# A new split of late expert weights and of outputs over the batches, with the transposes of a shared tile placed inside the next up group

### What does this kernel compute?

```python
x = x + attn(layernorm(x))          # 16 query heads, 4 key heads of 32, RoPE, causal softmax, output weights
x = x + 0.6 * sigmoid(si[:, :, None] + sj[:, None, :] + b) + 0.4 * layernorm(x)   # si, sj from ctx
h = layernorm(x)
# each token takes its two best of 8 experts by softmax(h @ gate_w.T), weights renormalised
moe = sum over experts e of cw[e] * ((silu(g) * u) @ w2[e]),  g, u = split(h @ w1[e])   # 512 -> 2*352 -> 512
shared = (silu(h @ sw1.T) * (h @ sw2.T)) @ sw3.T
x = x + moe + shared
```

### What does the change do?

Slots 3 and 4 become late pieces too, so there are 18 of them instead of 12; their loads are issued by ScalarE, one a shared tile. The first is made in the last attention batch, and the last three at the first routed steps. The weights of experts in slots 7 and 8 are exchanged, and the table of tiles takes its offset from a list of hops. POOL's subtractions for slots 0 to 2 are spread between the masks of the following batch, each batch's outputs are spread between the next batch's row scores, ScalarE makes the affine step of the last batch's rows, and parts of the routing work move to other tiles. In each shared tile, the three transposes of the tile before come behind the first eight up products. The diff, cut to its core:

```diff
-LATE = [5, 8, 6, 7]
+LATE = [3, 4, 5, 8, 6, 7]
...
-SCATTERED = (((0, 1), (2, 3), (4, 5), (6, 7)), ((8, 9), (10, 11, 12), (13, 14, 15)))
-EARLY_UNIT = {6: 1, 11: 7}
-LATE_UNIT = {5: 0, 6: 2, 7: 3, 8: 4, 9: 5, 10: 6, 11: 8, 12: 9, 13: 10, 14: 11}
+SCATTERED = (((0, 1, 2), (3, 4), (5, 6), (7,)), ((8, 9), (10, 11, 12), (13, 14, 15)))
+EARLY_UNIT = {4: 3, 5: 4}
+LATE_UNIT = {1: 1, 3: 2, 6: 5, 7: 6, 8: 7, 9: 8, 10: 9, 11: 10, 12: 11, 13: 12, 14: 13, 15: 14}
+LOADED_AT = {0: 3, 2: 4, 4: 5, 5: 6, 6: 7, 7: 8, 8: 9, 9: 10, 10: 11, 11: 12, 12: 13, 13: 14, 14: 15, 15: 16}
...
+
+SOURCE = {7: 8, 8: 7}
+LAST_FROM = 16
...
-        def pipeline(eng, n, step):
+        def pipeline(eng, n, step, cut=4, at_cut=None):
 
 
             loops = (n - 7) // 4
             for i in range(4):
                 step(i)
-            with eng.Fori(0, loops) as j:
-                for i in range(4):
-                    step(j * 4 + (4 + i), i)
+            for lo, hi in ((4, cut), (cut, 4 + 4 * loops)):
+                if lo == cut and at_cut is not None:
+                    at_cut()
+                if hi > lo:
+                    with eng.Fori(0, (hi - lo) // 4) as j:
+                        for i in range(4):
+                            step(j * 4 + (lo + i), i)
             for i in range(4 + 4 * loops, n):
                 step(i)
...
+                    if has(b, -1) and 2 <= u < 2 + sum(LOW_CUTS):
+                        low_cut(b - 1, u - 2)
...
-            def low_part(s, h):
-
+            def low_cut(s, k):
+
+                h, i = (0, k) if k < LOW_CUTS[0] else (1, k - LOW_CUTS[0])
                 o, dst, n, _ = halves[h]
-                pool.wait_ge(wst_ok, s * 2 + (h + 1))
-                for at in range(0, n, n // LOW_CUTS[h]):
-                    ins = pool.tensor_tensor(w_cols(s * WN, dst + n + at, n // LOW_CUTS[h]),
-                                             stage[:, o + at:o + at + n // LOW_CUTS[h]],
-                                             w_cols(s * WN, dst + at, n // LOW_CUTS[h]), ALU.subtract)
-                ins.then_inc(wlo_ok, 1)
-                pool.wait_ge(wlo_ok, s * 2 + (h + 1))
-                load_half(s + 1, h)
+                w = n // LOW_CUTS[h]
+                if i == 0:
+                    pool.wait_ge(wst_ok, s * 2 + (h + 1))
+                ins = pool.tensor_tensor(w_cols(s * WN, dst + n + i * w, w), stage[:, o + i * w:o + (i + 1) * w],
+                                         w_cols(s * WN, dst + i * w, w), ALU.subtract)
+                if i == LOW_CUTS[h] - 1:
+                    ins.then_inc(wlo_ok, 1)
+                    pool.wait_ge(wlo_ok, s * 2 + (h + 1))
+                    load_half(s + 1, h)
...
                 if has(b, 1):
                     add_bias(b)
-                for h in range(2):
-                    low_part(b, h)
 
...
             pool.wait_ge(st_out, stored(B - 1))
             pool.wait_ge(zeroed, 16 * 3)
-            for h in range(2):
-                add_shared(h)
-                low_part(B, h)
-            pool.wait_ge(hlo_ok, NT * B)
-            for c in range(2):
-                pool.iota(meta[:, c, :, 0].bitcast(I32), pattern=[[P, TT]], base=0, channel_multiplier=1).then_inc(ids_ok, 1)
-            added = 2
-            add_shared(added)
...
             for part, groups in enumerate(SCATTERED):
                 pool.wait_ge(route_ok, 2 * part + 2)
-                if part == 0:
-                    pool.wait_ge(ids_ok, 2)
                 for group in groups:
                     for t in group:
                         scatter(t, part)
+                    added += 1
+                    add_shared(added)
+                while part == 0 and added < 6:
                     added += 1
                     add_shared(added)
...
+            def split_h3(b):
                 for t in range(NT):
                     a.wait_ge(h3_ok, NT * b + t + 1)
                     a.activation(high_half(b, t), x3s[:, t, :], ACT.Copy).then_inc(hhi_ok, 1)
+
+            def combine_last(t):
+                a.wait_ge(ch_x2ln, 2 * B)
+                a.activation(xr_last[:, t, :], xr_last[:, t, :], ACT.Identity, bias=lnB[:, t:t + 1],
+                             scale=lnA[:, t:t + 1]).then_inc(aff_ok, 1)
...
+            def load_piece(u):
+
+                s, p = SOURCE.get(LATE[u // 3], LATE[u // 3]), u % 3
+                o, _, n, _, r = pieces[p]
+                src = w2[s] if p == 2 else w1[s, p * (D // 2):(p + 1) * (D // 2), :]
+                a.wait_ge(piece_lo, u - 2)
+                a.dma_start(stage[:, o:o + n].rearrange("p (k n) -> p k n", n=r),
+                            src.rearrange("(k p) n -> p k n", p=P)).then_inc(piece_in[p], 16)
+
             def high_piece(u):
 
                 s, p = LATE[u // 3], u % 3
                 o, dst, n, _, _ = pieces[p]
                 if u < 3:
-                    a.wait_ge(stage_in[p // 2], (B + 1) * 16 + 16)
+                    a.wait_ge(stage_in[p // 2], B * 16)
...
                 if u == 0:
...
-                if u == 9:
+                if u == 15:
                     a.wait_ge(up_ps, 3 * NT)
                     a.wait_ge(table_ok, 2)
+                    for part, (lo, hi) in enumerate(PARTS):
+                        a.wait_ge(sc_out[part], 32 * (hi - lo))
                 a.activation(w_cols(s * WN, dst, n), stage[:, o:o + n], ACT.Copy, scale=WSCALE).then_inc(piece_hi, 1)
...
                 if has(b, 1):
                     rope(b + 1)
                 copy_sj(b)
-                if not has(b, 1):
-                    form_h3(b - 1)
-                    pair_exps(0)
-                for half in range(2):
-                    high_part(b, half)
-                    scale_stage(b, half)
                 if has(b, 1):
+                    for half in range(2):
+                        high_part(b, half)
+                        scale_stage(b, half)
                     negmax(b + 1, 0)
                     if has(b, -1):
                         form_h3(b - 1)
+                        split_h3(b - 1)
+                else:
+                    high_piece(0)
+                    form_h3(b - 1)
+                    pair_exps(0)
+                    split_h3(b - 1)
 
             batches(a, batch)
...
                         a.wait_ge(hlo_ok, NT * B)
                     a.activation(y_buffer(y_slot(i - 2)), ps[:, DN_BANK[i % 2], :], ACT.Copy, scale=1.0 / WSCALE)\
                         .then_inc(y_ok, 1)
+                if i in LOADED_AT and i >= 1:
+                    load_piece(LOADED_AT[i])
+                if i == 1:
+                    tanh_sums(B - 1)
+                if i == 4:
+                    split_h3(B - 1)
+                if i == 8:
+                    pair_exps(1)
+                if i in LATE_UNIT and i >= 2:
+                    high_piece(LATE_UNIT[i])
+                if i == 3:
+                    high_piece(EARLY_UNIT[i + 1])
                 gate_silu(i, i % 2)
                 if i == 0:
-                    tanh_sums(B - 1)
+                    load_piece(LOADED_AT[i])
+                    high_piece(LATE_UNIT[i + 1])
                 if i == 1:
-                    high_part(B, 0)
-                if i == 2:
-                    scale_stage(B, 0)
-                    high_part(B, 1)
+                    for t in range(NT):
+                        combine_last(t)
                 if i == 3:
-                    scale_stage(B, 1)
                     form_h3(B - 1)
-                if i == 7:
...
-                    high_piece(LATE_UNIT[i])
-                if i + 1 in EARLY_UNIT:
+                if i == 4:
                     high_piece(EARLY_UNIT[i + 1])
 
...
                     a.activation(y_buffer(slot), ps[:, DN_BANK[k], :], ACT.Identity, scale=mw[:, k:k + 1])\
                         .then_inc(y_ok, 1)
+                if static(i) and i == 0:
+                    load_piece(n_units - 1)
                 if not static(i) or i < RT:
                     gate_silu(i + TT, k)
+                if static(i) and 1 <= i <= 3:
+                    high_piece(n_units - 4 + i)
...
             def form_x3(b, t):
                 ch = Chain(v, ch_f3, NT * b + t)
                 v.wait_ge(th_ok, NT * b + NT)
-                ch.link(v.tensor_scalar(xr_of(b)[:, t, :], xr_of(b)[:, t, :], lnA[:, t:t + 1], lnB[:, t:t + 1], ALU.mult, ALU.add))
+                if not has(b, 1):
+                    v.wait_ge(aff_ok, t + 1)
+                else:
+                    ch.link(v.tensor_scalar(xr_of(b)[:, t, :], xr_of(b)[:, t, :], lnA[:, t:t + 1], lnB[:, t:t + 1], ALU.mult, ALU.add))
                 v.scalar_tensor_tensor(out=x3s[:, t, :], in0=x3s[:, t, :], scalar=0.3, in1=xr_of(b)[:, t, :],
...
                 invert_sums(b, 3)
                 if has(b, -1):
                     ins = x3_stat(b - 1, 0)
-                for k in range(6):
-                    if has(b, 1):
+                if has(b, 1):
+                    for k in range(6):
```

(177 more changed lines are left out.)

22 lines of the change are left out of this document (3 added, 19 removed).

### What did one profiled run look like?

The page is one execution under the profiler, slowest core; times in us unless marked ns, Lnnn a source line. Parts: engine busy times, 40 slices in busy tenths (PEclk is TensorE's granted clock), DMA queues, the critical chain, the costliest instruction groups (busy, mean ns, idle before and its releaser), DMA issues.

```text
span 789.9 us, 13891 instructions
## 1 busy us (share of the span) xinstructions
PE 676.9 (86%) x4632; PEld 357.6 (45%) x4633; DVE 451.2 (57%) x987; ACT 319.7 (40%) x489; POOL 333.8 (42%) x427
## 2 busy tenths in 40 slices
PE   2779998798987989698887589859999999999993
PEld 2324444243442444333444345535555556566561
DVE  6887586788987989967877747622111111111110
ACT  3125734258244671456585435512222222222221
POOL 2023532335233451524634575842454445445332
PEclk9959999699995999969999789979999999999997
DMA  8223153402634034449137499889899888988833
GB/s 278 80 78 116 55 116 84 136 2 66 165 97 144 26 109 80 122 157 191 56 85 201 141 162 152 138 168 156 132 129 122 137 134 129 134 140 124 131 54 40
DMA packets 110435, 94.15 MB, mean 119 GB/s; under 512 B 70768, under 2 KB 85104, under 8 KB 110384
## 3 DMA queue, kind: packets, MB, share of 16 engines
q1 hardware_dynamic: 92080, 50.26, 30.5%
q0 software_dynamic: 17056, 42.25, 28.4%
q10 hardware_dynamic: 1248, 0.98, 0.5%
HBM read 43.31 MB, written 23.53 MB: 85 GB/s over the span
## 4 chain that ended last, share of the span: by engine, by line
PE 47%; DVE 22%; SPq 8%; ACT 7%; DMA 6%; issue 5%; POOL 4%; ACTq 1%; POOLq 0%; DVEq 0%
PE ps L1763 19%; PE ps L1784 11%; DVE W L1181 7%; PE ps L1655 5%; SPq L497 3%; PE ps L1632 3%; PE ps L1669 3%; SPq L503 3%; POOL metad L774 2%; PE ps L1774 2%; DMA arena<-arena 2%; DMA W<-arena 1%; DVE W L1187 1%; ACT W L841 1%; PE ps L1634 1%
## 5 line engine op out<-in xcount | busy, mean ns | idle before, releaser
L1763 PE MATMUL ps<-W,arena 128*128 (+1 forms) x1032 | 161.5, 313 | 1.7 <-issue 1.5
L1784 PE MATMUL ps<-W,arena 128*128 (+3 forms) x495 | 121.6, 392 | 14.4 <-DVE arena L1483 14.4
L1181 DVE TENSOR_REDUCE W<-ps 128x1 f32<-128x384 f32 (+3 forms) x176 | 106.8, 637 | 39.2 <-PE ps L1634 38.3
L1763 PEld LDWEIGHTS ps<-W,arena 128*128 128x128 f16 x1032 | 100.5, 97 | 53.4 <-issue 4.6
L1478 DVE SCALAR_TENSOR_TENSOR arena<-ps,arena 128x352 f32<-128x352 f32 x55 | 28.8, 524 | 130.4 <-ACT arena L1048 127.3
L697 POOL TENSOR_SCALAR_AFFINE_SELECT W<-W 128x256 f32<-128x256 f32 x128 | 55.7, 443 | 112.1 <-ACT W L923 111.0
L923 ACT ACTIVATE W<-ps 128x1024 f32<-128x1024 f32 (+3 forms) x128 | 83.1, 705 | 40.7 <-PE ps L1669 40.0
L1655 PE MATMUL ps<-W 128*32 128x128 f32 (+3 forms) x1024 | 85.8, 454 | 10.4 <-DVE arena L1195 6.1
L1632 PE MATMUL ps<-arena,W 96*128 96x128 f16 (+3 forms) x256 | 74.0, 352 | 17.3 <-DVE W L1181 9.3
L712 POOL TENSOR_TENSOR W<-stage,W 128x352 f16<-128x352 f32 (+1 forms) x60 | 50.5, 891 | 84.9 <-ACT stage L967 84.8
L1784 PEld LDWEIGHTS ps<-W,arena 128*128 128x128 f16 (+1 forms) x495 | 48.7, 100 | 69.8 <-DVE arena L1483 14.7
(11 more groups left out here) (170 smaller groups left out, 955.7 us busy)
## 6 DMA issues: line engine op xcount, KB each, us to landing
stage<-in_w POOLq DMA_DIRECT2D x6, 1408.0 KB, 7.1
W<-W SPq DMA_DIRECT2D x84, 64.0 KB, 2.0
W<-in_x SPq DMA_DIRECT2D x5, 1024.0 KB, 5.4
stage<-in_w POOLq DMA_DIRECT2D x6, 768.0 KB, 5.6
out<-arena SPq DMA_DIRECT2D x17, 256.0 KB, 2.0
stage<-in_w SPq DMA_DIRECT2D x6, 704.0 KB, 12.6
out<-arena POOLq DMA_DIRECT2D x16, 256.0 KB, 6.9
arena<-in_x SPq DMA_DIRECT2D x3, 1024.0 KB, 5.7
```

The lines of the kernel that those rows point to most:

```text
L1181: v.tensor_reduce(m[:, g, t, h:h + n], ps[:, 7 - i % 2, 0:n * w].rearrange("p (h w) -> p h w", h=n), AX.X, ALU.max).then_inc(m_ok, 1)
L1763: ins = pe.matmul(ps[:, 1 + 2 * k + g, 0:FF], src[:, xpart + c, :], w_cols(off, part * W1N + c * 2 * FF + g * FF, FF), start=(n == 0), sto ...
L1784: ins = pe.matmul(ps[:, DN_BANK[k], :], left[0:r, k, c, :], w_cols(off, 2 * W1N + part * W2N + c * D, D, r), start=(n == 0), stop=(n == 8))
```

### What were the times without the change?

| what | before |
|---|---|
| median time | 794.1 us |
| profiled execution, time | 791.7 us |
| profiled execution, span | 789.9 us |
| granted TensorE clock, mean | 0.925 |
| TensorE busy | 676.9 us (86%) |
| VectorE busy | 451.2 us (57%) |
| ScalarE busy | 319.7 us (40%) |
| POOL busy | 333.8 us (42%) |
| first up product of the shared stage starts | 408.35 us |

### Did it help?

Change in run time: +1.4%.

The changed kernel took 806.57 us (median of 4 runs, 802.99 to 811.31) where the kernel before took 793.6 us beside it: a ratio of 1.0144, 95% interval 1.0099 to 1.0188. It is slower, by 1.4%, and the interval lies clear of 1. The profiled execution took 802.99 us, the fastest of the four. Every time given is the median of all executions, while a ratio is formed from those in the fast state alone, so it is not the quotient of two medians.

A forecast was written before the change was run, and what follows sets the result against it. It took TensorE's order of work in the shared stage as the bound. It summed 794.1 - 17 (waits and clock) + 4 (late loads) - 2 (attention) to 779 us, range 767 to 795.

The forecast's parts named there:

- the sum of the gains: Shared-stage waits of TensorE: 5 of 7.96, 5 of 8.18, 3 of 3.99, 4 for smaller waits and clock; 17 us off.
- the earlier count of the first half: Shared stage: counting the first half earlier, listed among the changes behind the 17 us off, with no size of its own.
- What bounds the kernel is TensorE's order of work: Shared stage: sixteen tiles take 121.8 us, would cost 94 at 5.87 each; other 28 us are waits and lower-clock matmuls.
- 5 of the last 7.96 us: TensorE's wait before the experts, read as one for weights, a late piece ScalarE stood 9.77 us for: 5 us off.
- 5 of the 8.18 us for the vector chain: Fourth shared tile: TensorE's 8.18 us wait for a vector chain shrinks by 5 us.
- 3 of the 3.99 us: First shared tile: TensorE's 3.99 us wait shrinks by 3 us.
- 4 for smaller waits and the clock: TensorE's smaller waits and lower-clock matmuls, counted with the shared stage's gains: 4 us off.
- 4 us for fifteen loads by ScalarE's queue: Shared tiles: 15 pieces instead of 9, used 11.7 us later, loads taking 12.6; ScalarE's wait reaches TensorE: 4 us charged.
- The prediction's rival of 803 us: Shared tiles: transfers set the pace, each piece 2 us late, 32 us of new waits less overlap; no separate chance given.
- 2 us off for attention: Attention stage: reordered outputs and POOL's cuts between masks give 2 us off, called a guess.
- The expert loop and the tail stay: Routed expert loop and kernel end: no change in time.

### Why was the prediction wrong?

The prediction was 779 us, with a chance of 0.75 of a gain over 1%; the kernel took 806.57 us, 1.4% slower. **The main cause: the new split lets POOL send its first sixteen scatters of token numbers 35 us earlier (421.7 instead of 456.4), into the stores of the last batch's rows, on DMA engines that also carry the late weight loads. The DMA engines were then 96% busy at 108 GB/s, ScalarE waited 9.9 us for the stores, and the chain from those rows to the first routed tile was late.** With nothing but POOL's order put back (the scatters behind two adds and the last batch's low halves) the changed kernel took 792.12 us instead of 806.57, a ratio to the kernel before of 0.9944 instead of 1.0144; with those scatters left out and the order of POOL's adds kept, the ratio was 0.9834.

**The step that failed** is the sum of the gains. It took 17 us out of TensorE's waits one by one, as if each would give way by itself, and it listed the earlier count of the first half among the gains and put what its scatters would do to other transfers at nothing. What the runs showed in its place: these scatters cost about 14.5 us, and without them the shared stage (first up product to first routed up product) is 8.2 us shorter than in the kernel before (124.4 against 132.6 us), half of the 17. Step by step:

- *What bounds the kernel is TensorE's order of work; sixteen tiles took 121.8 us and would cost 94, so 28 us are to be won.* The sixteen tiles took 132.6 us. The product at 530.11, read as the end of the stage, is a down product of the fourteenth tile. And the waits are not prices of their neighbours. Most of them hang from one chain: norm of the last batch, stores, halves, transposed rows, logits, ranking, scatters, gather, transposed rows of the first routed tile. Those rows landed 129.6 us after the first up product before and 137.1 us after. As long as the chain is that long, a TensorE that runs ahead only waits elsewhere.
- *5 of the last 7.96 us, since it was a wait for weights.* A late load did stand there (ScalarE waited 9.77 us for it), but it was late because of the chain: SyncE issues it behind its wait for the landing of all scatters and behind four loads of token numbers. The first routed tile's rows were issued for transposing at 527.74, landed 10.2 us later at 537.9, and TensorE began on them at 540.96. So a quicker load alone could win 3.0 us at most. In the changed kernel the load has a queue of its own, and TensorE waits 13.61 us for the rows themselves:

```profile
517.34 4.93 SPq L575 DMA_DIRECT2D arena<-metad  x4
522.32 0.43 SPq L569 DMA_DIRECT2D stage<-in_w  x1
...
527.74 1.32 SPq L580 DMA_TRANSPOSE arena<-arena  x1
```

- *5 of the 8.18 us for the vector chain.* The vector chain did get shorter, by more than that: the norm was ready 22.6 us after the first up product instead of 36.3. Yet TensorE waited 8.79 us in that place, now because ScalarE stood before the stores. The gain was right, and it was given back at the next link.
- *3 of the 3.99 us, 4 for smaller waits and the clock.* The 3.99 us went. The clock did not rise where it counts: in 445 to 472 us the mean granted clock was 0.75, against 0.82 before, as TensorE waited for the transposed rows.
- *4 us for fifteen loads by ScalarE's queue, each of which takes 12.6 us and is used 11.7 us later.* The mechanism did not occur: the loads landed in 6.1 us and ScalarE hardly waited for them. They cost something else, the transfers of others. With all of them cut to 8 KB the shared stage took 123.0 us instead of 138.6, 6.9 us of it behind the logits, where the scatters of the first half play no part. The prediction's rival of 803 us, pieces that come late because the transfers set the pace, is near to the measured time by luck: the pieces were never late.
- *The transposes behind a third of the up products* had no term of their own. Alone on the kernel before they cost 0.4% (797.73 against 793.61 us, ratio 1.0041, 1.0005 to 1.0078): TensorE's small waits of 1.35 and 1.19 us go, but VectorE does its ranking behind the low half of a tile. From the logits to the first gather it took 60.3 us instead of 54.5. With the scatters moved back as well, this stretch took 62.8 us with and, in a run on another chip, 61.4 us without this part of the change, and the shared stage 124.4 and 126.3 us. So its cost in the changed kernel is not settled.
- *2 us off for attention*: the shared stage began 0.9 us later in the profile, and between 409.3 and 418.3 us in others with the same stages ahead, so this term can't be seen. *The expert loop and the tail stay*: they grew by 4.4 us, 2.4 of them in the first routed tile at the lower clock.

What remains open: why the chain from the logits to the first gather is still 62.8 us with the scatters moved back, 8.3 us more than before. Moving the transposes back as well took 1.4 us off it, and cutting the loads, with the scatters early, 2.0 us (60.5 instead of 62.5); these were not taken away together.

A page bears on the mechanism. The Trainium skill, "DMA: Bandwidth & Descriptors", Specifications, gives 512 B as the least transfer for line rate and says that below it the DMA engine does a read-modify-write. A scatter here writes 8 bytes per row, 1 KB in all. The trace agrees in so far as POOL's queue held the DMA engines 60.1% of the time for 0.47 MB with twelve scatters and 28.4% for 0.79 MB without. But small packets as such do not do it: in these stretches the run without the scatters had 1,009 packets under 512 B, and the changed kernel 409. That a read-modify-write is the reason, no run here shows.

### What carries over to other kernels?

Before counting waits off, follow the chain that starts the next stage and ask of each wait what else would end at the same moment; a gain on the engine that waits is worth no more than the slack of that chain, here 3.0 us, until the chain itself is shorter. Count the tiles before giving a wait to a stage: TensorE's last long wait here stood inside the shared stage and not at its end. When work is freed to start earlier, look at what its transfers will cross: here sixteen indirect writes of 1 KB each cost the DMA engines far more than their bytes say, and they belonged behind the stores and transposing transfers on which others wait. An engine's queue order is sometimes a useful brake: here POOL's two adds and its wait on the low halves ahead of the scatters, dropped with the old order, were worth 14.5 us.

### What did the runs show of the hardware?

- DMA share (how long the DMA engines were busy) and GB/s came apart: 76% busy at 76 GB/s with the scatters and no full loads, 79% at 199 GB/s with full loads and no scatters, 96% at 108 GB/s with both. The 256 KB stores of the rows landed in 2.0 to 4.0 us in the kernel before, 4.1 to 5.6 us beside loads alone, 4.9 to 11.4 us beside scatters alone, and in up to 16 us beside both.
- TensorE came back from its wait of 13.61 us at the lower clock: granted 0.50 (1.2 GHz) from 540 to 550 us and 0.86 from 550 to 560, and its first up group took 6.17 us against 3.74 in the steady loop.
- Tiny VectorE operations are stretched by POOL's subtractions. In the kernel before, an operation on 128x4 floats took 4.20 us while four of POOL's subtractions of two SBUF operands ran for 3.52 us, and 0.16 us once they had ended; in the change, where these subtractions are elsewhere, no such stretch is seen in the chain:

```profile
415.19 4.20 DVE L1112 TENSOR_TENSOR W<-W 128x4 f32<-128x4 f32 x1
415.85 3.52 POOL L712 TENSOR_TENSOR W<-stage,W 128x384 f16<-128x384 f32 x4
...
419.82 0.16 DVE L1112 TENSOR_TENSOR W<-W 128x4 f32<-128x4 f32 x1
```

  The Trainium skill, "GPSIMD Engine Reference", section 8, says that POOL shares its SBUF interfaces with VectorE and that they contend when a VectorE instruction is in a 2-port mode or has two SBUF inputs; the trace agrees, with 4.20 against 0.16 us for the same operation of two inputs. One-input operations of such a chain took 0.74 to 0.78 us beside POOL and 0.17 us without. About half of the 13.7 us by which the norm was ready sooner came from here: its last vector chain ran from 434.93 to 444.8 before and from 429.20 to 432.0 after, 7.1 us less, and it also began 6.7 us sooner.
